# VectorE's order in a unit of attention: sums, result copies and scaling directly behind the rotation, norms, low halves and the keys' steps last

## The diff under test

In the loop over the units VectorE's calls stand in another order. No operation is added or taken away, and no other engine's program is touched.

```diff
                     block_copy(4, sgT[:], ps_o[:, 0:KH * BATCH].rearrange("p (k b) -> p k b", k=KH), s_skv)
+                if n >= 1:
+                    sums(n - 1)
                 if n >= 3 and n % 2 == 1:
                     turn_o((n - 3) // 2)
-                if n >= 1:
-                    sums(n - 1)
                 if n == 1:
                     block_norm()
-                if n >= 5 and n % 2 == 1:
-                    ln_c((n - 5) // 2)
+                scale(n)
                 if n >= 4 and n % 2 == 0:
                     if n == 4:
                         dve.wait_ge(s_r1, 4)
                     ln_b((n - 4) // 2)
+                if n >= 5 and n % 2 == 1:
+                    ln_c((n - 5) // 2)
                 if n >= 8 and n % 2 == 0:
                     x2_lo((n - 8) // 2)
                 if n == 14:
                     route_b(0)
                     route_halves(0)
                 if n in (4, 5, 6):
                     (k_norm, k_rope, k_weight)[n - 4](1)
-                scale(n)
                 if n == 0:
                     block_sum()
```

## The program it belongs to

```python
q = (h @ w_qc @ w_qup).reshape(b, t, H, D).transpose(0, 2, 1, 3)
q = _rms(_rope(q, cos, sin), q_norm_w)
...
sw_k = _rope(_rms(h @ w_k, k_norm_w), cos, sin)
sws = jnp.einsum('bhtd,bsd->bhts', q, sw_k) / np.sqrt(D)
sws = jnp.where(mask, sws, -jnp.inf)
p_full = jax.nn.softmax(jnp.concatenate([sws, sink], axis=-1), axis=-1)
sw_out = jnp.einsum('bhts,bsd->bhtd', p_full[..., :t], sw_v)
...
x = _layernorm(x + _L0_attn_ref(x, ...))
x = _layernorm(x + _L0_xattn_ref(x, ctx, ctx, decay))
x = _layernorm(x + _L0_ffn_ref(x, ...))
```

## The kernel as it stood

| | |
|---|---|
| median of 3 runs | 277.16 us (276.92 to 277.67) |
| the profiled execution, its own time | 279.15 us |
| its span | 277.3 us |
| PE busy | 239.8 us (86%) |
| PEld busy | 195.6 us (71%) |
| DVE busy | 166.4 us (60%) |
| ACT busy | 156.6 us (56%) |
| POOL busy | 167.4 us (60%) |
| mean granted TensorE clock | 0.961 |

### Profiler output for the unedited kernel

The page is one execution under the profiler, slowest core; times in us unless marked ns, Lnnn a source line. Parts: engine busy times, 40 slices in busy tenths (PEclk is TensorE's granted clock), DMA queues, the critical chain, the costliest instruction groups (busy, mean ns, idle before and its releaser), DMA issues.

```text
span 277.3 us, 6123 instructions
## 1 busy us (share of the span) xinstructions
PE 239.8 (86%) x1909; PEld 195.6 (71%) x1925; DVE 166.4 (60%) x408; ACT 156.6 (56%) x536; POOL 167.4 (60%) x187
## 2 busy tenths in 40 slices
PE   7899689787889988799958899899899999999960
PEld 2656566665678776577747688779699998998940
DVE  0368777667988887674966574688323333323781
ACT  2467676776578878669473534332355555552124
POOL 8276766976778789976867788371034444443034
PEclk9999799999979999899997999999999999999995
DMA  6980384657766971101115869523433433112704
GB/s 190 388 297 2 101 245 116 189 150 203 199 190 163 268 188 41 38 20 41 22 38 145 243 171 298 165 80 88 132 102 118 120 120 99 57 57 89 277 12 139
DMA packets 59439, 38.83 MB, mean 140 GB/s; under 512 B 35888, under 2 KB 55088, under 8 KB 59408
## 3 DMA queue, kind: packets, MB, share of 16 engines
q1 hardware_dynamic: 57392, 33.19, 42.0%
q0 software_dynamic: 1872, 5.25, 5.4%
q10 hardware_dynamic: 144, 0.00, 0.0%
HBM read 18.05 MB, written 16.18 MB: 123 GB/s over the span
## 4 chain that ended last, share of the span: by engine, by line
PE 51%; DVE 16%; POOL 11%; ACT 7%; issue 7%; DMA 4%; SPq 3%; ACTq 0%; POOLq 0%; DVEq 0%
PE ps_s L1037 5%; PE ps_p L1084 4%; PE ps_o L1084 3%; POOL s_ex L1212 3%; PE ps_q L1063 3%; PE ps_q L732 3%; PE ps_q L1065 3%; PE ps_q L1064 3%; PE ps_q L733 3%; PE ps_q L734 3%; DMA xT_sb<-xT_in 3%; ACT junk L515 2%; PE ps_s L857 2%; SPq L366 2%; PE ps_t L1048 2%
## 5 line engine op out<-in xcount | busy, mean ns | idle before, releaser
L1270 POOL DMA_INDIRECT picked<-ye,xg x23 | 22.1, 959 | 42.8 <-ACT ye L671 42.5
L515 ACT ACTIVATE junk<-ps_q 128x128 f32<-128x128 f32 x128 | 33.7, 318 | 0.0
L515 ACT ACTIVATION_READ_ACCUMULATOR junk<-ps_q 128x1 f32 x128 | 31.3, 250 | 0.0
L1212 POOL TENSOR_TENSOR s_ex<-s_raw,m_sb 128x520 f32<-128x520 f32 x16 | 18.9, 1179 | 15.3 <-DVE m_sb L1423 15.3
L1164 POOL TENSOR_TENSOR q_r<-q_r,nhalf 128x8 f32<-128x8 f32 x16 | 26.4, 1647 | 1.3
L1204 POOL TENSOR_TENSOR qs<-q_a,q_b 128x512 f32<-128x512 f32 x16 | 22.9, 1431 | 6.0 <-DVE q_b L1388 6.0
L1037 PE MATMUL ps_s<-sw_dn,s_sb 128*128 128x256 f32 (+1 forms) x96 | 24.3, 385 | 0.4 <-DVE s_sb L1649 0.3
L1660 DVE TENSOR_TENSOR xg_lo<-ps_t,xg_hi 128x256 fp32r<-128x256 f32 x23 | 9.8, 424 | 24.4 <-ACT xg_hi L650 24.4
L857 PE MATMUL ps_s<-kT,xT_sb 128*64 128x64 f32 x512 | 20.5, 239 | 3.9 <-issue 3.5
L524 ACT COPY xT_sb<-ps_t 128x512 f32<-128x512 f32 x32 | 18.0, 636 | 8.9 <-PE ps_t L838 8.9
L1263 POOL DMA_INDIRECT slots<-x2x,row x16 | 17.5, 1093 | 9.1 <-DVE row L1527 5.2
(11 more groups left out here) (245 smaller groups left out, 708.0 us busy)
## 6 DMA issues: line engine op xcount, KB each, us to landing
slots<-pad SPq DMA_DIRECT2D x8, 1024.0 KB, 5.2
vg<-vg_tok SPq DMA_DIRECT2D x32, 128.0 KB, 2.7
xg<-slots SPq DMA_DIRECT2D x23, 136.0 KB, 2.1
yy<-picked SPq DMA_DIRECT2D x4, 512.0 KB, 5.2
sw_raw<-wffn_in SPq DMA_DIRECT2D x6, 256.0 KB, 4.4
e_raw<-wffn_in SPq DMA_DIRECT2D x16, 88.0 KB
xT_sb<-xT_in SPq DMA_DIRECT2D x2, 512.0 KB, 5.6
w_raws<-w_qup_in SPq DMA_DIRECT2D x2, 512.0 KB, 8.8
```

What stands on the lines that cost most here:

```text
L515: nc.scalar.activation(junk[:, c % 2], ps_q[:, h * D:(h + 1) * D], ACT.Square, accum_out=q_ss[:, u % 2, h:h + 1]).then_inc(s_q_ss, 1)
L1212: nc.gpsimd.tensor_tensor(s_ex[:], s_raw[:, u % 2], bc(m_sb[:, u % 2].unsqueeze(2), [P, HALF, SEQ + 1]), ALU.subtract).then_inc(s_sub, 1)
L1270: nc.gpsimd.indirect_dma_start(out=picked, out_offset=bass.IndirectOffsetOnAxis(ap=xg[:, i % XB, HID:HID + 1].bitcast(U32), axis=0), in_=y ...
```

## Timing with the edit

Faster: a run takes 3.2% less time than it did.

The changed kernel took 269.63 us (median of 4 runs, 268.11 to 269.96) where the kernel before took 277.42 us on the same chip: 7.8 us less, ratio 0.968, 95% interval 0.960 to 0.977. The ratio is estimated from the single runs and is not the quotient of the two medians, which is 0.972. Medians and ratios here are of fast runs and leave out one slow run (over 1.5% above the fastest of its kernel) of each of two later kernels: 276.56 us with only the once-only steps moved, whose profile is the one shown, and 278.85 us with TensorE's waits filled. The profiled span fell from 277.3 to 268.0 us. The mean granted TensorE clock rose from 0.961 to 0.979.

A forecast was written before the change was run, and what follows sets the result against it. TensorE, nearly back to back in sixteen units of about 7 us, was held up by waits for the probabilities' copy. 5 us gained less 1 us for rotation gave 4 us; 277.2 - 4.2 = 273.0 us, range 269.0 to 276.6.

The forecast's parts named there:

- A late scaling ends in an idle TensorE one unit on: VectorE's late scaling delays GpSimd's subtraction, ScalarE's exponential and the probabilities' copy behind it, for which TensorE waits ten us in all.
- The 10 us of waits halved, 5 us: TensorE's waits for the probabilities' copy between 40 and 165 us, 7.6 and 2.5 us, were to halve, gaining 5 us.
- About 0.4 us in each of twelve units: The 5 us gain from shorter TensorE waits, spread as about 0.4 us over each of twelve units.
- 2.05 us in an even unit, by the chain of waits: Around 123 us the chain runs through the second norm and low half, 123.31 to 125.36, ahead of the scaling: 2.05 us.
- The lateness of the odd unit: Scores end at 100.85 us but the scaling starts at 101.88, behind the 1.23 us normalisation: about 1.0 us.
- of unit 14 (about 2 us): The routing's first steps, some ten small VectorE operations, move behind the scaling in unit 14: about 2 us.
- can win back no more than it waits: TensorE's gain is capped at its 10 us of waits for the probabilities' copy and a little in the last units.
- A cost of about 1 us for the later rotation: Norms (2 us) and keys' steps moved behind the scaling delay VectorE's next rotation; with some slack there, about 1 us lost.
- The late hits of the routing: Feared slowdown: late routing hits hold up TensorE in unit 15; with norms delaying the rotation, 279 us; slower had chance 0.09.
- The later stages pass it on: The later stages, where TensorE is the busy engine, should pass on the 4 us gained in the units.

## Afterwards

### Why the prediction had the right sign and cause, and too small a size

The main cause of the 7.8 us is the earlier scaling. VectorE's scaling of the scores used to start 1.2 to 3.8 us after the scores did, behind norms, low halves, keys' steps and routing. Now it starts 1.2 us after them in nearly every unit. With the scaling alone moved the kernel took 270.11 us against 278.94 us, the full ratio of 0.968. With only the sums put ahead of the result's copies it took 278.94 us, no change that shows.

- **"A late scaling ends in an idle TensorE one unit on": right.** The way is VectorE's maximum, GpSimd's subtraction, ScalarE's exponential, and behind that in ScalarE's program order the copy of the probabilities that TensorE waits for. The value products' wait for this copy fell from 7.6 to 3.2 us, that of the transposes of x2 from 2.5 us to nothing worth a row.
- **"The 10 us of waits halved, 5 us": this term was too small.** 6.9 of the 10.1 us went. Of what stayed, 1.2 us is a wait of unit 3, ahead of the first scaling that moved, and 1.0 us that of unit 11. TensorE waits a little longer than before for other things, though: 0.5 us for the x2 norm, 0.4 us more for a copy of ScalarE in unit 15, 0.3 us for the routing's hits, and the 0.4 and 0.3 us of the rotation below. Halving was a guess where each wait could have been followed back to its scaling.
- **"About 0.4 us in each of twelve units", evenly: wrong as a picture.** The intervals of units 5, 6, 12 and 15 lost 1.4, 1.8, 1.5 and 1.8 us, those of units 8 and 13 lost 0.0 and 0.2 us, and unit 14 grew by 1.3 us. The big ones in 5, 6 and 15 follow scalings that were 1.6, 2.5 and 1.9 us late, where steps that run only once had been added to the norms. With only these once-only steps moved the kernel took 273.95 us (of 278.94), with only the norms and low halves moved 272.85 us (of 278.49): neither half is the whole.
- **"2.05 us in an even unit, by the chain of waits": mis-sized.** The norm and the low half fill 2.05 us of the chain in unit 12, but most of that ran while the scores were still running. The scaling was 1.74 us behind the scores' start and is 1.20 us now: 0.54 us late. The lateness of the odd unit read from the scores' end (1.0 us) and of unit 14 (about 2 us) came out at 0.98 and 1.90 us.
- **TensorE "can win back no more than it waits", with no term for the clock: missing.** Before, TensorE's granted clock fell from full (2.4 GHz) to half (1.2 GHz) near 78, 116 and 146 us, right behind waits of 1.91, 1.79 and 2.00 us. In the changed kernel it fell once in the units, near 124 us. With the old order on VectorE and matmuls without use in those waits the kernel took 274.63 us against 278.94 us, ratio 0.988 (0.981 to 0.995), and no unit of its profile had a low clock. By the ratio that is 3.4 us, from 1.5 to 5.4 us by the interval. Its profile is 4.5 us shorter, but 1.6 us of this lie ahead of the first filled wait, where nothing differs; 2.0 us lie from unit 5 to unit 15 and 0.9 us behind. So how large the clock's part is stays open within those bounds. The Trainium skill, page "TensorE: Matmul & The Clock Gate", section "Part 1: The HAM clock gate", puts an idle TensorE at 1.2 GHz and a busy one at 2.4 GHz. The trace agrees behind the three waits, and so does the run with these waits filled; the fall near 124 us, with no such wait ahead of it, it does not explain.
- **"A cost of about 1 us for the later rotation": near.** The q product's wait for ScalarE's squares rose from 1.4 to 1.8 us over the units, and one wait of 0.32 us for the turned q is new in unit 7. The late hits of the routing, which I feared in unit 15, hold TensorE for 0.29 us.
- **"The later stages pass it on": right on balance.** From unit 15's scores to the first expert product it is 49.2 us in both kernels. But in this stretch the kernel before has the low clock, from 146 to 150 us, and the changed one has not. With the old order and no low clock (the waits filled) the stretch took 48.4 us, and with the scaling ahead of the norms and a low clock 49.9 and 50.0 us in two profiles. So the later norms cost about 0.8 us there, which the prediction did not have, and the better clock paid for it.

The range of 269.0 to 276.6 us held the time, near its lower end. The forecast change of 4.2 us (its own terms add up to 4, and 4.2 was taken off) is 1.5% of the time. The measured one is 7.8 us by the medians and 3.2% by the ratio, about twice as large. The step that failed is the size of the sum's main term: the waits for the copy, which it halved to 5 us, fell by 6.9 us. The clock, for which it had no term at all, gave more on top, between 1.5 and 5.4 us by the run with filled waits. How the missing 3.6 us divide between the two stays open.

### What to carry to other kernels

In an engine that works in program order, put the operation on which other engines wait directly behind what it needs, and whatever has slack behind it: here VectorE was busy for only 60% of the span, and yet its order cost 3% of the time. Read its lateness unit by unit, from the end of what it needs to its own start, not from the length of the steps ahead of it on the chain. When a removed wait is 1.8 to 2 us long on a nearly full TensorE, look at the granted clock behind it too, since the gain can be larger than the wait.

### What the runs showed of the hardware that I had not expected

A low clock can be free. Before, the clock was 0.50 and 0.64 from 78 to 82 us, and unit 7's interval was 7.57 us. With the old order and TensorE's waits filled with matmuls without use, the clock there was 1.00 and the interval 7.77 us, because TensorE now waited 1.08 us in unit 7 for the late copy instead. From unit 5's scores to unit 7's both took 16.69 us. The same fall near 116 us cost 1.25 us.

The clock does not always fall behind a wait, nor only there. Near 124 us in the changed kernel it fell to 0.50 although TensorE's last wait over 0.4 us was at 107 us, and unit 14 grew from 7.24 to 8.54 us with it; with the scaling alone moved, where the clock stayed full there, the unit took 7.23 us. Around 30 us TensorE idled for 1.60 and 1.03 us before and for 1.50 and 1.03 us now, and only the first kernel had the low clock, at 1.4 us in unit 1. I did not find what decides this. All seven kernels measured here have the same order up to that point: in two of the profiles unit 1 took 9.3 us at the full clock, in the five others 10.8 to 11.9 us with a low one.

The same VectorE operation took very different times, the long one each time beside a large GpSimd operation. The DVE rows are steps of the keys' rotation in unit 5, before:

```profile
71.29 1.22 POOL L1219 TENSOR_TENSOR s_sb<-s_ex,l_sb 128x512 f32<-128x512 f32 x1
...
71.53 1.26 DVE L1402 TENSOR_TENSOR w_raws<-w_raws,tab_sb 128x256 f32<-128x256 f32 x1
72.71 0.28 DVE L1403 TENSOR_TENSOR w_raws<-w_raws,tab_sb 128x128 f32<-128x128 f32 x1
```

and in the changed kernel, where L1403 and not L1402 runs beside a large GpSimd operation (the subtraction, from 69.77 us, 1.10 us long):

```profile
69.54 0.41 DVE L1402 TENSOR_TENSOR w_raws<-w_raws,tab_sb 128x256 f32<-128x256 f32 x1
69.87 1.14 DVE L1403 TENSOR_TENSOR w_raws<-w_raws,tab_sb 128x128 f32<-128x128 f32 x1
```

The larger one went from 1.26 to 0.41 us and the smaller from 0.28 to 1.14 us. With the norms behind the scaling but the keys' steps ahead of it, L1402 and L1403 were both short (0.44 and 0.28 us), and the third step, L1405, took 1.36 us beside GpSimd's L1204, where it took 0.28 us in the two kernels above. The Trainium skill, page "GPSIMD Engine Reference", section "8. Key points", says that GpSimd shares its SBUF interfaces with VectorE and that instructions with two SBUF inputs contend. All these rows have two such inputs, and the traces agree. No experiment here isolates it.
